# Attention LSTM with expert layer: the exponentials' transposes moved behind whole score and value groups in the tensor engine's queue

## What was changed

The last round of the second group's scores is issued ahead of the first group's transposes, with the rest of its scores. The last round of the first group's values is issued ahead of the second group's transposes and of the product of h with the output weights. No operation is added or removed.

```diff
                 pe.wait_ge(s_hT, kb + 1)
-                scores(1, (3, 2, 1))
+                scores(1, (3, 2, 1, 0)).then_inc(s_sc, 1)
                 transpose_exp(ka, 0)
-                scores(1, (0,)).then_inc(s_sc, 1)
                 if t + 1 < T:
                     h_gates(t + 1, 0)
                 tail_values(ka, 0)
-                values(0, (3, 2, 1))
+                values(0, (3, 2, 1, 0)).then_inc(s_vl, 1)
                 transpose_exp(kb, 1)
                 h_out(0)
-                values(0, (0,)).then_inc(s_vl, 1)
                 tail_values(kb, 1)
                 values(1, (3,))
                 transpose_attn(ka, 0)
```

## The computation

```python
def attend(h):
    q = h @ Wq.T
    scores = jnp.einsum('bc,bsc->bs', q, context)
    alpha = jax.nn.softmax(scores, axis=-1)
    ctx = jnp.einsum('bs,bsc->bc', alpha, context)
    return jnp.tanh(jnp.concatenate([ctx, h], axis=-1) @ Wout.T + b_out)

def step(carry, x_t):
    h, c, attn = carry
    inp = jnp.concatenate([x_t, attn], axis=-1)
    gates = inp @ W_ih.T + b_ih + h @ W_hh.T + b_hh
    i, f, g, o = jnp.split(gates, 4, axis=-1)
    c = jax.nn.sigmoid(f) * c + jax.nn.sigmoid(i) * jnp.tanh(g)
    h = jax.nn.sigmoid(o) * jnp.tanh(c)
    attn_out = attend(h)
    return (h, c, attn_out), attn_out

xs = jnp.swapaxes(_layernorm(x), 0, 1)
_, outs = jax.lax.scan(step, init, xs)
x = x + jnp.swapaxes(outs, 0, 1)
z = _layernorm(x)
gates = softmax(top2_masked(z.mean(axis=1) @ gate_w.T + gate_b))
x = x + einsum('be,beso->bso', gates, gelu(expert_products(z) + expert_b))
```

## The kernel as it stood

| | |
|---|---|
| time, median of 3 | 1180.73 us (1180.47 to 1182.45) |
| the profiled execution | 1184.74 us, span 1182.9 us |
| TensorE matmul busy | 1125.5 us (95%) |
| VectorE busy | 726.3 us (61%) |
| ScalarE busy | 571.2 us (48%) |
| share of the last-ending chain: TensorE, VectorE, ScalarE | 78%, 10%, 6% |
| mean granted TensorE clock | 0.995 of full speed |

### Its profile

The page is one execution under the profiler, slowest core; times in us unless marked ns, Lnnn a source line. Parts: engine busy times, 40 slices in busy tenths (PEclk is TensorE's granted clock), DMA queues, the critical chain, the costliest instruction groups (busy, mean ns, idle before and its releaser), DMA issues.

```text
span 1182.9 us, 71453 instructions
## 1 busy us (share of the span) xinstructions
PE 1125.5 (95%) x31806; PEld 761.2 (64%) x31806; DVE 726.3 (61%) x3351; ACT 571.2 (48%) x1869; POOL 237.7 (20%) x584
## 2 busy tenths in 40 slices
PE   5999999999999999999999999999999999979998
PEld 2666666666766676667666666666666666644443
DVE  4455555655555555555555555555555555549998
ACT  1344444444444444444444444444444444439887
POOL 1011111111111111111011111111111111019997
PEclk9999999999999999999999999999999999989999
DMA  5211111111111111111111111111111111001222
GB/s 231 61 49 48 42 44 49 39 48 49 48 48 47 40 48 38 49 49 49 46 44 48 44 38 49 48 49 49 47 43 45 47 39 47 26 22 50 76 72 72
DMA packets 71524, 61.47 MB, mean 52 GB/s; under 512 B 8368, under 2 KB 57776, under 8 KB 70704
## 3 DMA queue, kind: packets, MB, share of 16 engines
q1 hardware_dynamic: 70496, 55.47, 14.7%
q10 hardware_dynamic: 720, 1.44, 0.3%
HBM read 35.91 MB, written 20.97 MB: 48 GB/s over the span
## 4 chain that ended last, share of the span: by engine, by line
PE 78%; DVE 10%; ACT 6%; issue 3%; POOL 0%; POOLq 0%
PE bank L886 17%; PE bank L861 16%; PE bank L984 9%; PE bank L879 7%; PE bank L842 7%; PE bank L849 5%; PE bank L787 5%; PE bank L894 3%; PE bank L869 3%; DVE aw L623 3%; ACT expo L456 2%; PE bank L785 2%; PE bank L872 2%; DVE masked L610 2%; ACT tg L463 2%
## 5 line engine op out<-in xcount | busy, mean ns | idle before, releaser
L861 PE MATMUL bank<-keys,hT 128*8 128x154 f32 (+3 forms) x8192 | 325.8, 295 | 10.2 <-DVE hT L630 3.3
L886 PE MATMUL bank<-vals,aw 128*8 128x128 f32 (+3 forms) x8192 | 309.5, 272 | 2.0 <-issue 1.9
L861 PEld LDWEIGHTS bank<-keys,hT 128*8 128x8 f32 (+3 forms) x8192 | 186.8, 89 | 102.7 <-DVE hT L630 45.2
L456 ACT ACTIVATE expo<-masked,neg_max 128x154 f32<-128x154 f32 x256 | 108.7, 425 | 225.2 <-DVE neg_max L610 225.2
L886 PEld LDWEIGHTS bank<-vals,aw 128*8 128x8 f32 (+3 forms) x8192 | 206.2, 88 | 6.1 <-issue 4.1
L463 ACT ACTIVATE tg<-bank 128x128 f32<-128x128 f32 x256 | 70.9, 277 | 112.9 <-PE bank L842 112.8
L371 POOL TENSOR_TENSOR zsum<-zsum,z 128x128 f32<-128x128 f32 x64 | 29.2, 456 | 444.9 <-DVE z L663 444.9
L634 DVE TENSOR_REDUCE den<-expo 128x1 f32<-128x154 f32 x256 | 79.1, 309 | 63.0 <-ACT expo L456 63.0
L486 ACT ACTIVATE ctx_attn<-bank,bo 128x32 f32<-128x32 f32 x256 | 73.6, 287 | 85.5 <-PE bank L894 84.9
L984 PE MATMUL bank<-zT,ew 128*128 128x512 f32 x256 | 114.8, 602 | 0.0
L842 PE MATMUL bank<-wg,ctx_attn 128*32 128x128 f32 x2032 | 109.5, 279 | 4.2 <-ACT ctx_attn L486 0.8
(11 more groups left out here) (106 smaller groups left out, 1750.0 us busy)
## 6 DMA issues: line engine op xcount, KB each, us to landing
x_gate_rows<-x_rows SPq DMA_DIRECT2D x64, 256.0 KB, 2.8
x_gates<-x_gate_rows SPq DMA_DIRECT2D x256, 64.0 KB, 2.1
ctx_attn<-in_ctx_dup SPq DMA_DIRECT2D x4, 1024.0 KB, 12.1
xb<-in_x_tbd SPq DMA_DIRECT2D x64, 64.0 KB, 2.1
xo<-in_x_tbd SPq DMA_DIRECT2D x16, 256.0 KB, 2.7
out<-res SPq DMA_DIRECT2D x16, 256.0 KB, 2.0
xa<-in_x_tbd SPq DMA_DIRECT2D x63, 64.0 KB, 2.0
wf<-in_w_gates ACTq DMA_DIRECT2D x1, 832.0 KB, 12.3
```

The source lines that it names most:

```text
L456: act.activation(expo[g][:, :], masked[g][:, :], ACT.Exp, bias=neg_max[g][:, 0:1], scale=-1.0).then_inc(s_ex, 1)
L861: last = mm(ps_row[g][rows_of(j, width), :], pair_of(hT[g], j * NP + i, i), keys[:, g * J * NP + j * NP + i, :], start=(i == NP - 1), stop ...
L886: last = mm(ps_val[g][rows_of(j, width), :], pair_of(aw[g], j * NP + i, i), vals[:, g * J * NP + j * NP + i, :], start=False, stop=(i == 0 ...
```

## Expected

The prediction took the in-order tensor engine to bound the recurrent steps. It summed 1180.7 + 28 (second group) + 6 (first group, odd steps) to about 1215 us, range 1205 to 1223.

## Timing with the edit

The edit cost 3.6% of the run time.

The changed kernel takes 1222.15 us (1221.83 to 1223.67, four runs), the kernel before in the same comparison 1180.6 us: a ratio of 1.0355 (1.0338 to 1.0371), slower by about 41.5 us. The profiled execution of the changed kernel took 1222.1 us with a span of 1220.3 us. The profiled execution of before had been about 4 us above its median, so the two spans differ by 37.4 us only. The granted clock is 0.995 in both.

A forecast was written before the change was run, and what follows sets the result against it.

The forecast's parts named there:

- Second group: Second group's transposes, weights and tail products, every step: start 0.22 us later behind four value products; 28 us over 128 steps.
- The wait that was named as the visible sign: Before the second group's tail products: the wait for placed weights grows from 0.34 to about 0.56 us.
- First group, even step: Moved score products, 0.21 us, fit into the transposes' 0.45 us wait for the exponential: nothing gained, nothing lost.
- First group, odd step: Gap of only 0.13 us before the transposes; about 0.1 us lost, 6 us over 64 steps.
- The first group's values finish earlier: In the queue, 0.2 us earlier; not collected, since the transposes wanting them sit behind the second group's tails.
- The way to a faster kernel that was named: Even steps' filled 0.45 us wait truly gained (13 us), later chain absorbs the rest: about 1167 us; faster 0.04.

## Looking back

### Why the prediction was right, and where a step was wrong

Main cause: four products at a time were taken out of the time in which the tensor engine has to wait for the vector engine anyway, and put ahead of the transposes that start that wait. Ahead they cost their full length, but for the score round of the even steps, which fell into another wait; behind they had been free. The first group's value products make up most of it: with only their last round moved, the kernel lost 25.2 us, with only the score round moved 12.3 us, with both 41.5 us. One extra matmul, set on either side of the second group's transposes, shows that the place decides: the changed kernel takes 1222.15 us, with the matmul behind them 1226.67 us, with the same matmul ahead of them 1289.85 us. The account below goes by odd and even steps, since the tensor engine's side products differ between them (the input's gate products stand in the even steps).

- **Second group: its transposes, and with them the weights and the tail products, start later by the four value products, 0.22 us in every step or 28 us.** Right. With only the value round moved the kernel took 1206.61 us against 1181.38 us, and both kinds of step grew by 0.24 us. The transposes started 0.22 us later (1.10 instead of 0.88 us after the first group's tails), and the trip from there to the tails kept its length (0.69 against 0.66 us). The wait that was named as the visible sign, 0.56 us, was not what the trace shows: the loads of the tail products wait 0.43 us and the matmuls 0.32 us. In the earlier order the loads had run out ahead of the matmuls: the four value products that began at 615.14 occupied the array, the part of the engine that multiplies, until about 615.36 (an estimate from their 0.22 us), so only about 0.26 us of the 0.34 us before the tails at 615.62 were idle time of the array. The shift of the starts was the sound measure, not the sum of a bracket and a shift.
- **First group, even step: the moved score round costs nothing, as it fits into the wait for the exponential.** Right. With only the score round moved the even step took 8.03 us, before 8.04. The wait for the exponential shrank from 0.45 to 0.19 us, and the tails start 0.68 us after the transposes in both.
- **First group, odd step: the round half fits into a gap of 0.13 us, and about 0.1 us is lost, 6 us in all.** This is the step that failed. It measured 0.28 us (7.54 to 7.82 us with only the score round moved), 64 x 0.28 = 18 us. In the trace of the kernel before, the prediction took the end of the score loads at 605.22 and the first load of the transposes at 605.35 for a wait of 0.13 us that the round could fill. The loads run ahead: the 24 score matmuls of this stretch need 0.78 us at 0.0325 us each (eight of them took 0.26 us, 605.50 to 605.76) and began with their loads at 604.58, so the array was busy until 605.36, and the transposes' matmuls began at 605.38. Single starts in the trace agree: the score matmuls come in fours, 0.13 us apart, the last four at 605.25. There was no gap to fill. The Trainium skill's page "TensorE: Matmul & The Clock Gate", section "The mechanism" in its part on packing small matmuls, says that the engine pulls weight loads ahead of matmuls in flight when they go to row groups that do not conflict or to the background weight buffer. The trace agrees that loads run ahead, by 0.14 us at the end of this stretch; which of the two it was is not shown.
- **The first group's values finish earlier, but nothing is gained by it, since the transposes that want them stand behind the second group's tails.** Right. The scalar engine's attention output waited longer for its transposes (105.4 us instead of 65.9 us between 200 and 1000 us), and the stretch from the second group's tails to the loads of the next step's gate products stayed at 1.10 us (615.62 to 616.72 before, 619.16 to 620.26 after).
- **The way to a faster kernel that was named, at about 1167 us: the filled 0.45 us wait is truly gained.** It did not come about. That wait ended with the exponential, and filling it took the score round away from the wait that follows, so the even step stayed as it was.
- **What no step foresaw:** irregular stalls of the tensor engine, 10.3 us over the steps of the kernel before, fell to 0.5 us in the changed one. With 28 us for the second group and 18 us for the first the forecast would have been 1227 us; these stalls account for the kernel landing lower, at 1222.15 us. Their sum is known from the profiled execution alone, which took about 4 us longer than the median of the kernel before, so they may be fewer in the others. So 1215 us was close in part by luck: two omissions, 12 us and up to 10 us, have opposite signs.

### What to carry to other kernels

In an in-order queue with a wait to fill, work that is ready belongs directly behind the instruction that starts another engine's trip, not ahead of it; moved ahead, it delayed the trip here by its whole length and left the wait empty. The filling should be few instructions: one matmul in the wait cost 4.5 us over the kernel, twelve small products 19 us. Filling a wait helps only if the filling is not taken from a later wait of the same chain; the even step, where it was, took 8.03 us after 8.04. Whether the array is idle is read from the starts of the matmuls, not from the gaps between weight loads, which ran 0.14 us ahead here.

### What the hardware showed that was not expected

- A single matmul with all 128 rows and columns of the array and 128 moving columns (two matmul instructions) took 0.42 us to the next start, while four tail products with 8 columns of weights each and the same 128 moving columns (eight matmul instructions) took 0.22 us in all, from 613.72 to 613.94 in the kernel with the matmul behind. Ahead of the transposes, its load also began 0.22 us after the array's loads had run out.
- The same instructions stalled irregularly for 10.3 us in the order of before and for 0.5 us in the changed order. Twelve small products behind the transposes brought the sum to 17.3 us, one longer matmul there to 0.9 us. The stalls stand at one place of each block of 256 instructions of the tensor engine. Stalls of its weight loads of more than 0.15 us that only "issue" ends, without those that return regularly, were counted between 60 and 1040 us of each trace. There are 24 in the kernel before (9.4 us), all of them 193 to 197 instructions behind a multiple of 256, and 23 of them 193 or 194. There are 41 with the twelve products behind (16.3 us), at 193, 194 and once 200, and 2 in the changed kernel, at 193 and 194. 256 instructions are one packet of an instruction queue: the twelve products add 48 loads and matmuls a step, 6144 in all, and the queue moved 24 packets more (the first line is from the kernel before, the second from the one with the twelve products behind).

```profile
q8 instruction: 249, 4.08, 1.4%
...
q8 instruction: 273, 4.47, 1.6%
```

- The supply of instructions is what these stalls point to. In the kernel before the 24 ended 1.2 to 2.0 us after a packet had landed, and the median block began 2.1 us after one. This median is 1.8 us with the twelve products behind, 2.5 us in the changed kernel, and 2.8 us with the one matmul ahead, where no such stall is left: the more instructions in a given time, the smaller the lead in these four kernels. No run changed the supply by itself, so the cause is not isolated. The Trainium skill's page "Runtime: NRT & Kernel Launch", section "Instruction fetch mechanics", says that instructions are streamed in blocks of 16 KiB and that crossing a block is mostly hidden. The trace agrees: 4.08 MB in 249 packets are 16.4 kB each, and 24 of the 238 block starts of the kernel before stalled.
